# Preparation off VectorE, raw rows transposed, maxima sent in two halves, six score groups masked afterwards

## The chip, the cores and the metric

One Trainium2 chip, eight cores, one launch. Each core computes two of the sixteen sequences (256 tokens each, 512 tokens per core) with its own copy of all weights; the cores exchange nothing. The time is that of the slowest core, in device microseconds (us).

## What is computed

A decoder layer with pre-norm: self-attention with 16 heads of 8 channels and a second layer norm inside it, cross-attention to 64 context rows, and a mixture of 8 experts whose gates are an entmax over all experts, so every token goes through every expert.

```
x = x + attn(layernorm(x))        # causal softmax over 256 tokens, then layernorm * gamma + beta, then Wo
x = x + xattn(ctx, ctx, layernorm(x))   # one head of 128 channels, 64 keys, biases bq, bv, bo
x = x + ffn(layernorm(x))         # out = sum over e of gate_e * (relu(x W1_e + b1_e) W2_e + b2_e)
```

All of it is fp32. TensorE multiplies in a shorter format here, so every operand is split in a high half and the rest ("low half"), and a product is the sum of three: low weight with high rows, high with high, high weight with low rows.

## The kernel before

Five engines run one list of steps each, written out as tables of names in `PE_ORDER`, `ACT_ORDER`, `DVE_ORDER`, `POOL_ORDER` and `SP_ORDER`. An engine works off its list strictly in order; steps of different engines meet by semaphores. `QK.6@s+2` on TensorE (PE) is step QK number 6, its result goes to PSUM bank s, and two idle products (filler) run ahead of it. Banks s, t, w are double ones for MAX and SC; S, T, W are the second halves of these, m and y single. A step waits until the step before it in its bank has been read (`drained`), and a reader waits for `filled`. ScalarE is ACT, VectorE is DVE, GpSimd is POOL; SP only issues DMAs. Fillers that are written at F2 steps are not issued.

The first batch has the even, the second the odd numbers of T, S, N, R and WO, XS, PT, XO, BT 0 and 1; QK.0 to 7, MAX.0 to 5, SC.0 to 7 and PV.0, PV.1 are the first batch's, the rest the second's. The steps, in the order of the data:

- Preparation: `w4` splits four weight matrices, `cT` the context, `xwq` builds and splits the levelled query weight of cross-attention (`tilt` is its mean row), `wr` the router's, `gwo` the output weight times gamma, `w1.e` and `w2.e` the experts' weights: ACT makes the high half, POOL (or DVE) the low one. `kp`, `vp`, `ka`, `vo` are tables made of the context.
- `S.n` statistics on DVE (its last instruction makes var_eps), `R.n` POOL's power -0.5 (rstd), `N.n` normalising on DVE (ln), `T.n` transposes on PE, then high half on ACT and low half on DVE. n = 2 * which + batch; which is 0 before self-attention, 1 for the norm inside it (att), 2 before cross-attention (x1), 3 before the experts (x2).
- `QK` eight parts of queries and keys per batch (PE; high half ACT, stacked by DVE). `MAX` six groups of score maxima per batch (PE makes the scores with a causal mask, DVE reduces each). `MT` transposes the maxima, DVE splits them, SP writes them as rows into the stacks, so that the score product subtracts them.
- `SC` eight score groups per batch: two mask products (line 564), four score products (line 571), the exponential on ACT to prob. `PV` two groups of values per batch, `BT` back to tokens, att on DVE, `WO` and x1, `XS` context scores, `PT` and `XO` and x2.
- `LG` router logits, `TH` the entmax threshold on POOL (twenty small instructions), `GV` gates on DVE, `GT` transposed and spread by SP's DMAs to gate_b.
- `F1.c` and `F2.c`, c = 0 to 47: first and second product of a chunk of 128 hidden units (256 or 512 tokens wide). Chunks 0 to 11 are experts 0 to 2 for the first batch, 12 to 23 for the second, 24 to 39 experts 3 to 6 for both, 40 to 47 expert 7. ACT makes h_f and most h_hi, `FH` is a high half made by DVE, DVE makes every h_lo. `Y.u` weights a unit's result by its gate; some are read from PSUM by ACT first.

The instructions of POOL and DVE that a step waits for inside its own engine cost a wait of their own (`settle`).

## Time and profile before

| | |
|---|---|
| profiled execution | 123.3 us, its span 121.5 us (cores 120.6 to 121.5) |
| three executions | 123.2, 123.3 and 128.49 us |
| PE busy | 110.7 us, 91% of the span |
| DVE busy | 89.2 us, 73% |
| ACT busy | 78.9 us, 65% |
| POOL busy | 41.6 us, 34% |

The page shows the slowest of the eight cores. Busy shares are means over stages that have different limits: up to 23 us preparation and the first maxima, to 43 us attention of the first batch, to 65 us the steps that depend on each other up to the experts, then the experts. Matmuls are pipelined, so rows of PE overlap and a row is longer than the distance to the next one. Where a row stands for several instructions (x3), its duration is that of all of them together.

### The profile page before, as it was taken

The numbers are of one execution on the slowest core, as the hardware profiler recorded it, in microseconds if no ns is written. First come the engines' busy times: TensorE is split into PE (matmuls) and PEld (weight loads), VectorE is DVE, ScalarE is ACT, GpSimd is POOL, SyncE is SP. The second block draws the span as 40 slices with busy tenths as digits, with TensorE's granted clock in tenths as the row PEclk, the third lists the DMA queues.
The fourth block names the chain that finished last, engine by engine and source line by source line (L and its number), as shares of the span: only waits on it lengthen the run. The fifth ranks groups of instructions, "written<-read, shape, count | busy, mean of one in ns | idle before, by whom it ended". The sixth has DMA issues, their size and how long they took to land.

```text
span 121.5 us, 2572 instructions; the slowest of 8 cores (120.6 to 121.5 us)
## 1 busy us (share of the span) xinstructions
PE 110.7 (91%) x818; PEld 83.5 (69%) x826; DVE 89.2 (73%) x239; ACT 78.9 (65%) x175; POOL 41.6 (34%) x78
## 2 busy tenths in 40 slices
PE   6897799899999998997989995999999999999980
PEld 2256546696556665665659995899887887888960
DVE  1496999995993355436877887887987669989972
ACT  3456398998226656934124878669997794978950
POOL 7391000919999802200230884037810000000000
PEclk9999999999999999999999999999999999999997
DMA  1999994000000000000000000581002830000002
GB/s 42 247 241 310 322 329 187 0 13 0 0 5 0 5 11 0 0 0 5 0 0 0 3 5 0 121 203 24 0 8 55 201 89 0 0 5 3 0 0 86
DMA packets 4559, 7.67 MB, mean 63 GB/s; under 512 B 641, under 2 KB 3266, under 8 KB 4546
## 3 DMA queue, kind: packets, MB, share of 16 engines
...
q14 instruction: 6, 0.05, 0.1%
...
## 4 chain that ended last, share of the span: by engine, by line
PE 57%; DVE 17%; DMA 7%; POOL 7%; issue 5%; ACT 4%; SPq 1%; ACTq 0%; DVEq 0%
DMA w_in<-w 7%; PE psum L479 7%; PE psum L483 6%; PE psum L480 6%; DVE negmax L1046 6%; PE psum L719 5%; PE psum L590 5%; PE psum L717 5%; PE psum L716 5%; PE psum L571 4%; PE psum L564 3%; PE psum L547 2%; PE psum L742 2%; PE psum L541 2%; ACT h_hi L885 2%
## 5 line engine op out<-in xcount | busy, mean ns | idle before, releaser
L885 ACT ACTIVATE h_hi<-psum,par 128x256 fp32r<-128x256 f32 (+1 forms) x37 | 20.2, 545 | 10.0 <-PE psum L483 6.2
L886 ACT ACTIVATE h_f<-psum,par 128x256 f32<-128x256 f32 (+1 forms) x48 | 25.6, 556 | 1.0 <-PE psum L483 0.8
L1110 DVE TENSOR_TENSOR h_lo<-h_f,h_hi 128x256 fp32r<-128x256 f32 (+1 forms) x48 | 23.2, 510 | 3.9 <-ACT h_f L886 2.4
L742 PE MATMUL psum<-idle_bf 128*128 128x512 bf16 x51 | 15.6, 413 | 3.8 <-DVE stacks L1037 1.3
L837 ACT ACTIVATE prob<-psum 128x768 f32<-128x768 f32 x16 | 12.2, 811 | 7.3 <-PE psum L571 7.3
L479 PE MATMUL psum<-f_t,w_lo 128*128 128x256 f32 (+1 forms) x48 | 16.5, 344 | 0.0
L719 PE MATMUL psum<-h_lo,w_hi 128*128 128x256 f32 (+1 forms) x48 | 15.7, 326 | 0.2
L716 PE MATMUL psum<-h_hi,w_lo 128*128 128x256 f32 (+1 forms) x48 | 15.5, 322 | 0.0
L480 PE MATMUL psum<-f_t,w_hi 128*128 128x256 f32 (+1 forms) x48 | 15.3, 319 | 0.0
L717 PE MATMUL psum<-h_hi,w_hi 128*128 128x256 f32 (+1 forms) x48 | 15.3, 318 | 0.0
L1046 DVE TENSOR_REDUCE negmax<-psum 128x4 f32<-128x1024 f32 (+1 forms) x12 | 14.1, 1220 | 1.5 <-PE psum L547 1.5
L483 PE MATMUL psum<-f_t,w_hi 128*128 128x256 f32 (+1 forms) x48 | 15.3, 318 | 0.0
L414 POOL TENSOR_TENSOR w_lo<-w_in,w_hi 128x512 fp32r<-128x512 f32 x7 | 8.7, 1267 | 11.4 <-ACT w_hi L860 11.4
L409 POOL TENSOR_TENSOR rstd<-var_eps,minus_half 128x2 f32<-128x2 f32 x8 | 5.6, 698 | 20.4 <-DVE var_eps L935 20.3
L742 PEld LDWEIGHTS psum<-idle_bf 128*128 128x128 bf16 x58 | 5.5, 105 | 9.4 <-issue 1.9
L420 POOL TENSOR_TENSOR w_lo<-w_in,w_hi 128x512 fp32r<-128x512 f32 x8 | 10.0, 1273 | 2.5 <-ACT w_hi L865 2.5
L719 PEld LDWEIGHTS psum<-h_lo,w_hi 128*128 128x128 f32 x48 | 9.0, 188 | 1.6 <-DVE h_lo L1110 0.8
L479 PEld LDWEIGHTS psum<-f_t,w_lo 128*128 128x128 f32 x48 | 9.0, 188 | 1.1 <-ACT h_f L886 0.4
L716 PEld LDWEIGHTS psum<-h_hi,w_lo 128*128 128x128 f32 x48 | 9.0, 188 | 0.8 <-ACT h_f L886 0.2
L480 PEld LDWEIGHTS psum<-f_t,w_hi 128*128 128x128 f32 x48 | 9.1, 189 | 0.7
L483 PEld LDWEIGHTS psum<-f_t,w_hi 128*128 128x128 f32 x48 | 9.0, 188 | 0.7
L717 PEld LDWEIGHTS psum<-h_hi,w_hi 128*128 128x128 f32 x48 | 9.0, 188 | 0.7
...
## 6 DMA issues: line engine op xcount, KB each, us to landing
w_in<-w SPq DMA_DIRECT2D x8, 512.0 KB, 11.8
...
```

What stands on the lines that cost most here:

```text
L479: pe.matmul(dst, w[1], m[0], start=start, stop=False)
L480: pe.matmul(dst, w[0], m[0], start=False, stop=False)
L483: return pe.matmul(dst, w[0], m[1], start=False, stop=stop)
L716: pe.matmul(dst, w2_lo[:, k, :], h_hi[:, c % HB, t], start=(fb == 0), stop=False)
L717: pe.matmul(dst, w2_hi[:, k, :], h_hi[:, c % HB, t], start=False, stop=False)
L719: last = pe.matmul(dst, w2_hi[:, k, :], h_lo[:, c % HB, t], start=False, stop=(fb == FB - 1))
L742: pe.matmul(one[b], idle_bf[:, 0:P], idle_bf[:, :], start=True, stop=True)
L837: act.activation(pair_of_heads(n), wide[BANK["SC", n]][:, :, 0:3 * P], ACT.Exp)\
L885: act.activation(h_hi[:, c % HB, t], src, ACT.Relu, bias=bias).then_inc(hhi_made[True], 1)
L886: act.activation(h_f[:, c % HB, t], src, ACT.Relu, bias=bias).then_inc(free[BANK["F1", c]], 1)
L1046: dve.tensor_reduce(negmax[:, tile, :].rearrange("p (j g) -> p j g", g=NG)[:, j:j + 2, gs], wide[BANK["MAX", n]].rearrange("p j (g s) -> p ...
L1110: dve.tensor_tensor(h_lo[:, c % HB, t], h_f[:, c % HB, t], h_hi[:, c % HB, t], ALU.subtract)\
```

## The change

- **Off DVE.** w4's and cT's low halves, the factor `lift` and xwq go to POOL; the mean row (tilt) is accumulated by ACT. Beta leaves `lift`, comes in a product of its own (`bwo`) and is added to all of x_t by DVE.
- **Raw rows.** T.2 to T.5 transpose att and x1 as they are, not ln. N.2 to N.5 are gone. Their rstd is multiplied in afterwards: at x1 (WO's result times rstd plus x_t) and at the context scores (XS's result times rstd plus `ls`, the scores of the query bias, a new product). The means fall out, since the columns of these weights are levelled.
- **Maxima in two parts.** MT.0 to MT.3 instead of MT.0 and MT.1: a step takes three of six maxima groups, and only the high half of them is used, so DVE copies once; each goes by one DMA. A score group waits for its own half.
- **Six score groups without masks.** SC.1, 2, 4, 5, 6 and 10 are multiplied without the two mask products; POOL zeroes the later keys in prob after the exponential, and PV waits for POOL there.
- **Gates by expert.** A Y step waits for the spread gates of its expert, not of all eight.
- **New orders** on all engines; of the lists the rows below show three places. DVE makes 8 high halves (11 before), ACT reads 6 unit results ahead of Y (3 before).

```diff
-R.0 R.1 masks.0 w1.6 w2.2 w2.1 w2.6 w1.2 w1.3 w1.0 w2.0 w2.7 w2.4 w1.4 w1.1 w1.7 w2.3 w2.5 R.2 R.4 R.3 R.6 R.5
-TH.0 R.7 TH.1
+R.0 R.1 lift.0 cT.0 masks.0 w4.0 xwq.0 w1.1 w1.3 w1.4 w2.4 w1.5 w2.6 w2.2 w2.3 w1.2 w2.0 SC.1 w2.1 SC.2 SC.4
+SC.6 SC.5 SC.10 R.2 R.4 w1.0 w1.7 w2.5 R.6 R.3 R.5 TH.0 R.7 TH.1
...
+            def maxima(n):
+                b, pair = divmod(n, 2)
+                drained(sp, "MT", n)
+                at = 2 * ROWS * pair + 3
+                sp.dma_start(words(stacks[at:at + ROWS + 1:ROWS, 0, :, tokens(b)]), words(nm[:, pair, tokens(b)]))\
+                  .then_inc(nm_stacked[n], 16)
...
+            def later_keys_out(n):
+                drained(pool, "SC", n)
+                p = pair_of_heads(n)[:, :, 0:2 * P].rearrange("p j (c t) -> p j c t", t=P)
+                pool.affine_select(out=p, in_=p, compare_op=ALU.is_ge, fill=0.0, base=0,
+                                   pattern=[[0, 2], [0, 2], [1, P]], channel_multiplier=-1).then_inc(scores_cleared, 1)
+            def four_weights(_):
+                pool.wait_ge(w4_hi, 1)
+                pool.tensor_tensor(w4[:, 1, :], par[:, W_V:W_V + 4 * P], w4[:, 0, :], ALU.subtract).then_inc(w4_made, 1)
+            def lift_of_wo(_):
+                pool.wait_ge(par_loaded, 16)
+                pool.tensor_scalar(lift[:, :], par[:, GAMMA:GAMMA + 1], -1.0 / P, None, ALU.mult).then_inc(lift_made, 1)
+            def context_in(_):
+                pool.wait_ge(c_hi, 1)
+                pool.tensor_tensor(cT[:, 1, :], c_t[:, :], cT[:, 0, :], ALU.subtract).then_inc(c_made, 1)
+            def level_xwq(_):
+                w, level = par[:, W_XQ:W_XQ + P], tilt[:, 1:2].to_broadcast([P, E])
+                pool.wait_ge(tilt_made, 1)
+                mark(pool.tensor_tensor(xwq[:, 0, :], w, level, ALU.add))
+                mark(pool.tensor_tensor(level_q[:, :], w, level, ALU.add))
+                settle()
+                pool.tensor_tensor(xwq[:, 1, :], level_q[:, :], xwq[:, 0, :], ALU.subtract).then_inc(xwq_made, 1)
...
+                if which in (1, 2):
+                    drained(pe, ("BT", "WO")[which - 1], b)
+                    return transposes(dst, norm_input(which), tiles(b))
+                return transposes(dst, ln, tiles(b), lambda at: pe.wait_ge(normed[b], 2 * (which > 0) + at + 1))
...
+                bare = n in CLEARED
+                if not bare:
+                    for j in strips:
+                        pe.matmul(dst[:, j % 2, 0:2 * P].rearrange("p (c t) -> p c t", t=P), causal[:, 0, :],
+                                  ident_bf[:, :].unsqueeze(1).to_broadcast([P, 2, P]), start=True, stop=True)
+                pe.wait_ge(nm_stacked[2 * b + n % 2], 16)
...
+                        m = 4 * n + 2 * v + half
+                        if m in CLEARED:
+                            pe.wait_ge(scores_cleared, place(POOL_STEPS, "SC", m))
+                        else:
+                            drained(pe, "SC", m)
...
+            def output_of_beta(_, dst):
+                pe.wait_ge(par_loaded, 16)
+                return pe.matmul(dst[:, 0:E], par[:, BETA:BETA + 1].to_broadcast([P, P]), par[:, W_O:W_O + P],
+                                 start=True, stop=True)
+            def scores_of_bias(_, dst):
+                drained(pe, "kp", 0)
+                bias = par[:, XBQ:XBQ + 1].to_broadcast([P, P])
+                pe.matmul(dst[:, 0:B * C], bias, words(kp[:, 0, :]), start=True, stop=False)
+                return pe.matmul(dst[:, 0:B * C], bias, words(kp[:, 1, :]), start=False, stop=True)
...
+            def tilt_of_xwq(_):
+                act.wait_ge(par_loaded, 16)
+                act.activation(level_q[:, :], par[:, W_XQ:W_XQ + P], ACT.Copy, scale=-1.0 / P, accum_out=tilt[:, 1:2])\
+                   .then_inc(tilt_made, 1)
...
+                for k in tiles(b):
+                    last = act.activation(cp[:, k, b * C:(b + 1) * C], c_scores[:, k, :],
                                           ACT.Exp, bias=cmax[:, k:k + 1], accum_out=csum[:, k:k + 1])
-                last.then_inc(free[BANK["XS", b]], 1)
+                last.then_inc(cp_made[b], 1)
...
+            def residual_base(_):
+                filled(dve, "bwo", 0)
+                dve.tensor_tensor(x_t[:, :, :], x_t[:, :, :],
+                                  one[BANK["bwo", 0]][:, 0:E].unsqueeze(1).to_broadcast([P, NT, E]), ALU.add)\
+                   .then_inc(free[BANK["bwo", 0]], 1)
...
+            def maxima_high(n):
+                b, pair = divmod(n, 2)
+                filled(dve, "MT", n)
+                dve.tensor_copy(nm[:, pair, tokens(b)], one[BANK["MT", n]][0:H // 2, 0:S]).then_inc(free[BANK["MT", n]], 1)
...
-                dve.tensor_tensor(x1[:, k, :], x_t[:, k, :], one[BANK["WO", b]][:, 0:S].rearrange("p (k e) -> p k e", e=E),
-                                  ALU.add).then_inc(free[BANK["WO", b]], 1)
+                drained(dve, "bwo", 0)
+                dve.wait_ge(rstd_made[b], 2)
+                for at, k in enumerate(tiles(b)):
+                    ins = dve.scalar_tensor_tensor(out=x1[:, k, :], in0=one[BANK["WO", b]][:, at * E:(at + 1) * E],
+                                                   scalar=rstd[:, 1, k:k + 1], in1=x_t[:, k, :], op0=ALU.mult, op1=ALU.add)
+                ins.then_inc(free[BANK["WO", b]], 1)
...
+                dve.wait_ge(rstd_made[b], 3)
+                drained(dve, "ls", 0)
+                for at, k in enumerate(tiles(b)):
+                    ins = dve.scalar_tensor_tensor(out=c_scores[:, k, :], in0=one[BANK["XS", b]][:, at * C:(at + 1) * C],
+                                                   scalar=rstd[:, 2, k:k + 1], in1=level_s[:, b * C:(b + 1) * C],
+                                                   op0=ALU.mult, op1=ALU.add)
+                ins.then_inc(free[BANK["XS", b]], 1)
+                drained(dve, "XS", b)
+                dve.tensor_reduce(cmax[:, 2 * b:2 * b + 2], c_scores[:, 2 * b:2 * b + 2, :], AX.X, ALU.max,
+                                  negate=True).then_inc(cmax_made[b], 1)
...
-                        dve.wait_ge(g_spread[b], 16 * NE)
+                        dve.wait_ge(g_spread[b][e], 16)
```

POOL, from its weights' low halves (w_lo) to the third rstd, before:

```order
L420 TENSOR_TENSOR w_lo<-w_in,w_hi 128x512 x3
L414 TENSOR_TENSOR w_lo<-w_in,w_hi 128x512 x3
L420 TENSOR_TENSOR w_lo<-w_in,w_hi 128x512 x3
L414 TENSOR_TENSOR w_lo<-w_in,w_hi 128x512 x3
L420 TENSOR_TENSOR w_lo<-w_in,w_hi 128x512 x2
L409 TENSOR_TENSOR rstd<-var_eps,minus_half 128x2 x5
```

The same engine in the changed kernel, from the tenth weight on (lines 444 and 450 subtract, 410 clears, 439 is rstd):

```order
L450 TENSOR_TENSOR w_lo<-w_in,w_hi 128x512
L410 AFFINE_SELECT prob<-prob 128x2x256
L450 TENSOR_TENSOR w_lo<-w_in,w_hi 128x512
L410 AFFINE_SELECT prob<-prob 128x2x256 x5
L439 TENSOR_TENSOR rstd<-var_eps,minus_half 128x2 x2
L444 TENSOR_TENSOR w_lo<-w_in,w_hi 128x512 x2
L450 TENSOR_TENSOR w_lo<-w_in,w_hi 128x512
L439 TENSOR_TENSOR rstd<-var_eps,minus_half 128x2 x3
```

Six clears came in, the first one ahead of the last early weight, and three weights moved behind the first batch's rstd of x1 (R.2, R.4).

PE, from SC.2 to the group MAX.8 ahead of SC.4, before (541 and 547 are mask and scores of MAX, 564 and 571 those of SC, 590 is PV):

```order
L564 MATMUL psum<-ident_bf,causal 128x256 x2
L571 MATMUL psum<-stacks 128x2x128 x2
L571 MATMUL psum<-stacks 128x128 x2
L541 MATMUL psum<-causal,ident_bf 128x512 x2
L547 MATMUL psum<-stacks 128x128 x8
L541 MATMUL psum<-causal,ident_bf 128x2x128 x2
L547 MATMUL psum<-stacks 128x256 x4
L564 MATMUL psum<-ident_bf,causal 128x256 x2
L571 MATMUL psum<-stacks 128x2x128 x2
L571 MATMUL psum<-stacks 128x128 x2
```

The changed kernel, from SC.2 (no mask in front of it) to MAX.9 (575 and 581 are MAX, 601 and 608 SC, 591 the transposed maxima, 794 fillers):

```order
L575 MATMUL psum<-causal,ident_bf 128x2x128 x2
L581 MATMUL psum<-stacks 128x256 x4
L794 MATMUL psum<-idle_bf 128x512 x2
L601 MATMUL psum<-ident_bf,causal 128x256 x2
L608 MATMUL psum<-stacks 128x2x128 x2
L608 MATMUL psum<-stacks 128x128 x2
L794 MATMUL psum<-idle_bf 128x512
L591 MATMUL psum<-ident,negmax 8x128 x2
L575 MATMUL psum<-causal,ident_bf 128x2x128 x2
L581 MATMUL psum<-stacks 128x256 x4
L575 MATMUL psum<-causal,ident_bf 128x512 x2
L581 MATMUL psum<-stacks 128x128 x8
```

SC.2's masks are gone, and a transposition of maxima (MT.2) with two fillers around SC.3 stands between the second batch's third and fourth group of maxima.

DVE, the second batch's maxima, before:

```order
L1046 TENSOR_REDUCE negmax<-psum 128x2x2 x2
L1046 TENSOR_REDUCE negmax<-psum 128x8
L1046 TENSOR_REDUCE negmax<-psum 128x2x2
L1046 TENSOR_REDUCE negmax<-psum 128x8
L1046 TENSOR_REDUCE negmax<-psum 128x2x2
L1053 CAST nm<-psum 16x256
L1055 TENSOR_TENSOR nm<-psum,nm 16x256
L999 SCALAR_TENSOR_TENSOR ka<-psum,ka 128x128
```

The changed kernel (1085 reduces, 1053 is w1.6's low half, 1093 copies transposed maxima):

```order
L1085 TENSOR_REDUCE negmax<-psum 128x2x2
L1085 TENSOR_REDUCE negmax<-psum 128x8
L1085 TENSOR_REDUCE negmax<-psum 128x2x2
L1053 TENSOR_TENSOR w_lo<-w_in,w_hi 128x512
L1093 CAST nm<-psum 8x256
L1085 TENSOR_REDUCE negmax<-psum 128x2x2 x2
L1085 TENSOR_REDUCE negmax<-psum 128x8
L1093 CAST nm<-psum 8x256
L1039 SCALAR_TENSOR_TENSOR ka<-psum,ka 128x128
```

The copies of the maxima are one instruction each, and the first of them stands, behind a weight, in the middle of the reductions.

## Rows read from the trace of the kernel before

**Rows 1.** Windows: length; busy PE, PEld, DVE, ACT, POOL; clock; DMA:

```profile
65.00:77.00 12.00, 10.62 (x83) 9.92 (x85) 9.54 (x38) 9.38 (x27) 6.31 (x21) 1.00 0.01 3
77.00:90.00 13.00, 12.98 (x98) 12.26 (x97) 10.85 (x35) 11.36 (x29) 6.32 (x20) 1.00 0.35 82
90.00:118.00 28.00, 27.89 (x146) 23.14 (x145) 23.38 (x45) 22.00 (x43) 0.00 (x0) 1.00 0.16 39
```

**Rows 2.** Timeline of PE (start us, us, line, operation; releaser): fillers, F1.0, F1.12:

```profile
1.18 6.34 PE L742 MATMUL psum<-idle_bf 128*128 128x512 bf16 x15 [1.18 <-DVE idle_bf L918]
...
65.06 0.38 PE L479 MATMUL psum<-f_t,w_lo 128*128 128x256 f32 x1
...
77.27 0.28 PE L479 MATMUL psum<-f_t,w_lo 128*128 128x256 f32 x1
```

**Rows 3.** Timeline of DVE, whole execution:

```profile
6.10 0.60 DVE L941 TENSOR_SCALAR ln<-x_t,mv,rstd 128x128 f32<-128x128 f32 x2
...
8.53 0.92 DVE L941 TENSOR_SCALAR ln<-x_t,mv,rstd 128x128 f32<-128x128 f32 x2
...
9.44 0.68 DVE L955 TENSOR_TENSOR w<-par,w 128x512 fp32r<-128x512 f32 x1
...
13.20 0.28 DVE L972 TENSOR_REDUCE tilt<-par 128x1 f32<-128x128 f32 x1
...
15.28 1.22 DVE L1046 TENSOR_REDUCE negmax<-psum 128x4 f32<-128x1024 f32 x1
...
19.27 3.48 DVE L1046 TENSOR_REDUCE negmax<-psum 128x8 f32<-128x1024 f32 x3
...
24.75 0.48 DVE L1037 SCALAR_TENSOR_TENSOR stacks<-part_hi,lo_k,psum 128x256 fp32r<-128x256 f32 x1
...
28.28 0.87 DVE L1037 SCALAR_TENSOR_TENSOR stacks<-part_hi,par,psum 128x256 fp32r<-128x256 f32 x2
...
35.40 2.36 DVE L1046 TENSOR_REDUCE negmax<-psum 128x8 f32<-128x1024 f32 x2 [0.22 <-PE psum L547]
...
59.14 0.60 DVE L1093 SCALAR_TENSOR_TENSOR x<-psum,crec,x 128x128 f32<-128x128 f32 x2
```

**Rows 4.** Chain that ended last (start us, us, what), around attention:

```profile
33.53 0.33 PE psum L564 x2
...
36.11 0.32 PE psum L564 x2
...
43.28 0.60 PE psum L600 x4
...
44.29 0.42 DVE att L1066
...
46.93 0.59 PE psum L503 x2
```

**Rows 5.** Waits, longest first (us in total, times, longest):

```profile
ACT w_hi L860 <- DMA w_in<-w: 1.1, 1, 1.1
```

**Rows 6.** Timeline of SP, the second weight matrix:

```profile
5.25 2.89 SPq L340 DMA_DIRECT2D w_in<-w  x4
```

**Rows 7.** The page's DMA issues (KB each, median us to landing):

```profile
w_in<-w SPq DMA_DIRECT2D x8, 512.0 KB, 11.8
```

**Rows 8.** Timeline of POOL, whole execution:

```profile
3.04 0.64 POOL L385 TENSOR_SCALAR_AFFINE_SELECT causal<-causal 128x512 bf16<-128x512 bf16 x1
...
8.75 0.55 POOL L401 MEMSET cp<- 128x512 f32 x1
21.26 1.27 POOL L414 TENSOR_TENSOR w_lo<-w_in,w_hi 128x512 fp32r<-128x512 f32 x1 [11.96 <-ACT w_hi L860]
...
80.99 0.42 POOL L441 TENSOR_SCALAR moments<-excess 128x16 f32<-128x16 f32 x1 [6.28 <-DVE excess L1132]
...
88.43 0.25 POOL L428 TENSOR_TENSOR mass<-halves 128x2 f32<-128x2 f32 x1
```

**Rows 9.** Timeline of ACT, an expert's high half:

```profile
72.64 0.47 ACT L885 ACTIVATE h_hi<-psum,par 128x256 fp32r<-128x256 f32 x1 [0.52 <-PE psum L719]
```

More of the change, by code:

```diff
@@ L137, in place @@
     return [s[1] for s in steps if s[0] == name].index(n) + 1
+CLEARED = [s[1] for s in POOL_STEPS if s[0] == "SC"]
 HI_BY_DVE = [s[1] for s in DVE_STEPS if s[0] == "FH"]
@@ L340, in _ @@
                 sp.dma_start(w2_in[:, 8 * k:8 * k + 8, :], w2[:, 8 * k:8 * k + 8, :]).then_inc(w2_loaded[k], 16)
-            def maxima(b):
-                for r in range(2):
-                    if r == 0:
-                        sp.wait_ge(nm_hi_made, place(DVE_STEPS, "MT", b))
-                    else:
-                        drained(sp, "MT", b)
-                    sp.dma_start(words(stacks[3 + 4 * r:P:ROWS, 0, :, tokens(b)]), words(nm[:, r, tokens(b)]))\
-                      .then_inc(nm_stacked[b], 16)
+            def maxima(n):
[4 more added lines that the diff above has]
+                  .then_inc(nm_stacked[n], 16)
             def spread_gates(b):
@@ L550, in max_scores, with maxima_transposed @@
                 return last
-            def maxima_transposed(b, dst):
-                for kind in range(6):
-                    drained(pe, "MAX", 6 * b + kind)
-                return [pe.transpose(dst[0:H, at * P:(at + 1) * P], negmax[:, k, :], ident[:, :])
+            def maxima_transposed(n, dst):
+                b, pair = divmod(n, 2)
+                for kind in range(3):
+                    drained(pe, "MAX", 6 * b + 2 * kind + pair)
+                heads = slice(pair * H // 2, (pair + 1) * H // 2)
+                return [pe.transpose(dst[0:H // 2, at * P:(at + 1) * P], negmax[:, k, heads], ident[:, :])
                         for at, k in enumerate(tiles(b))][-1]
@@ L573, in scores @@
                                          stacks[r, 0, g, b * S + q0:b * S + q0 + w],
-                                         start=False, stop=True, skip_group_check=True)
+                                         start=bare, stop=True, skip_group_check=not bare)
                 return last
@@ L802, in norm_hi @@
                 filled(act, "T", n)
-                dst, src = norm_rows(which)[:, 0, tokens(b)], one[BANK["T", n]][:, 0:S]
-                if which in (1, 2):
-                    ins = act.activation(dst, src, ACT.Identity, bias=1.0)
-                else:
-                    ins = act.activation(dst, src, ACT.Copy)
-                ins.then_inc(hi_made[b], 1)
+                act.activation(norm_rows(which)[:, 0, tokens(b)], one[BANK["T", n]][:, 0:S], ACT.Copy)\
+                   .then_inc(hi_made[b], 1)
             def part_high(n):
@@ L1168, in unit_weighed @@
                 dve.tensor_tensor(acc[:, t], acc[:, t], y, ALU.add).then_inc(summed, 1)
-            parts = {"S": statistics, "N": normalise, "wqk": query_key_weights, "w4": four_weights, "wr": router_weights,
-                     "cT": context_in, "xwq": level_xwq, "gwo": lifted_wo, "T": norm_lo, "lok": max_rows_of_keys,
+            parts = {"S": statistics, "N": normalise, "wqk": query_key_weights, "wr": router_weights,
+                     "gwo": lifted_wo, "bwo": residual_base, "T": norm_lo, "lok": max_rows_of_keys,
                      "w1": w1_rest, "w2": w2_rest, "QK": part_stacked,
-                     "MAX": maxima, "MT": maxima_split, "BT": attention, "WO": residual_1, "XS": context_maxima,
+                     "MAX": maxima, "MT": maxima_high, "BT": attention, "WO": residual_1, "XS": context_maxima,
                      "PT": context_lo, "XO": residual_2, "FH": hidden_hi, "F1": hidden_lo, "LG": logits, "GV": gates,
@@ L1184, in _ @@
             multiplied(dve, NC - 1)
[L1185 removed]
+            dve.wait_ge(g_spread[B - 1][e], 16)
             dve.wait_ge(summed, u - 1)
```

137 lines of the change are left out of this document (52 added, 85 removed).

## The prediction

> **What bounds the kernel now.** I read the windows by stage first, then the chain of waits, then the timelines of DVE, PE, POOL and ACT where the chain touches them. The profiled execution took 123.3 us, which is also the median of the three runs shown; its span is 121.5 us, so 1.8 us lie outside the span, and I keep those.
>
> From 90 to 118 us PE is busy 27.89 of 28.00 us, from 77 to 90 us 12.98 of 13.00 [rows 1]. There the expert layers run on PE without a gap, and only two things help: less work for PE, or an earlier start. F1.0 starts at 65.06 us; F1.12, the first product that needs the second batch's rows, starts at 77.27 us [rows 2]. Everything before is preparation and attention, in three pieces. Up to 22.75 us (19.27 + 3.48) VectorE's reductions of the first batch's maxima end last [rows 3]. From 28 to 43 us the chain stays on PE: a round of one score group and two maxima takes 2.58 us (33.53 to 36.11), of which 0.33 us are the two mask products [rows 4]. From 43.28 us on the first batch's dependent steps count: between the end of att (44.29 + 0.42 = 44.71 us) and its transposes (46.93 us) lie 2.2 us of statistics, POOL's power and the normalisation [rows 4].
>
> **Stage 1, to about 28 us.** I walk the new order of each engine with the durations of the rows. Ahead of T.0 stands one more filler; the first 15 took 6.34 us, 0.42 each, so the start is 0.4 us later [rows 2]. Off VectorE go w4's low half (0.68 us) and xwq's five instructions (13.20 to 15.28, less two query parts of 0.4: 1.3 us), and cT's, as short as one of those (0.3) [rows 3]. ScalarE no longer waits 1.1 us for the first weights between two query parts [rows 5]: w1's steps come later in its order. The reductions start at 14.3 us instead of 15.28. They cost 1.13 us each (three in 3.48, the last of them 1.22), and the first MT copy and T.1's low half, 0.4 each as other 128x256 instructions, now stand between the six [rows 3]: 14.3 + 6.85 + 0.8 = 21.95 us, 0.8 us earlier. But then VectorE has gwo, the new bwo (0.7, as w4's 128x512) and the second MT copy (0.4) to do; gwo is 0.85 (22.75 to 24.75, less T.1 and the two old MT instructions). Its next query part starts at 24.25 us; it was 24.75 [rows 3]. ScalarE could not serve it earlier: w2.1 now stands ahead of T.1, w2's first transfer is issued at 5.25 us and such a transfer lands 11.8 us later [rows 6, 7], so ScalarE stands from 13.5 to 17.1 us, and its ten further weight steps end at 23.8 us. With eight parts at 0.4 us and short waits the last ends at 27.9 us instead of 29.15 (28.28 + 0.87) [rows 3]. Gain 1.25 us.
>
> **Stage 2, 28 to 43 us.** Five of the first batch's eight score groups lose their masks: 5 x 0.33 = 1.6 us of PE [rows 4]. Yet the reductions, begun at 28.9 us, end at 38.1 by my walk (37.76 before, 35.40 + 2.36 [rows 3]): MT.2 sits between them and holds bank s until it is copied, w1.6 (0.7, as w4) stands on VectorE ahead of that copy, and the last three maxima find their banks late. So the 1.25 us are lost again. PV.1 starts at 41.05 us after ls (0.45, new), MT.3 and ka; vo and SC.8 have moved ahead of BT.0. BT.0 starts at 43.2 us; it was 43.28 [rows 4]. **Gain up to here: 0.1 us.**
>
> The clears are POOL's new work, and no row has one of 128x512 fp32. Nearest are 0.64 us (affine select, 128x512 bf16) and 1.27 us (w's subtraction, two inputs, fp32) [rows 8]; nothing speaks for less than 0.64. I take 0.65, since instruction and element count are the same. POOL starts its weights at 19.4 us, has done ten by 32.65, and SC.2's clear ends at 35.2; PV.0 comes up on PE at 36.1. SC.6 and SC.5 are exponentiated by 38.7 and 39.4 us, their clears end at 39.4 + 0.65 = 40.05 us, and PV.1 comes up at 41.05 anyway: hidden. At 1.27 us a clear PV.1 could start at 38.7 + 2 x 1.27 = 41.25, 0.2 us late, and PV.0 0.3.
>
> One thing speaks against w1.6 at its place. Two normalising instructions of VectorE took 0.92 us instead of 0.60 while POOL's memset of cp (0.55 us from 8.75) ran [rows 3, 8]. The Trainium skill ("SBUF — State Buffer", SBUF: two separate sides) says that a VectorE instruction with two inputs in SBUF and a GpSimd instruction that reads SBUF exclude each other for the whole instruction; w1.6 has two such inputs, and POOL's weights and clears run there without a break. By that rule w1.6 waits for a whole subtraction of POOL, and the sum would be up to 0.2 us more. By the row it waits 0.3 us. That is covered: after the maxima PE has vo (0.9 us) ahead of SC.7, the first step that needs the last reduction's bank. The sum goes by the row, with 0.
>
> **Stage 3, 43 to 65 us: where the gain is.** T.2 and T.4 transpose att and x1 as they are; statistics and rstd run beside them and are needed only at x1 and at the scaled context scores. T.2 is now held by PE's queue (SC.9 to SC.11) and starts at 45.55 us instead of 46.93 [rows 4]. T.2's halves, SC.12, SC.13 and WO.0 bring x1 to 48.9 us, although x1 now takes two instructions (0.60, as x2's [rows 3]) instead of one of 0.4. R.2 on POOL stands behind SC.10's clear and ends at 47.3 us; WO.0 ends at 48.25: hidden by 1 us. T.4 no longer waits for rstd and ln: 49.65 us. XS.0, the rescaling (0.5, two small instructions, new), the maxima (0.3) and the exponentials (0.7) end at 53.85 us; the two PV groups (2.9 us) lie beside that. BT.1 starts at 54.3, x2 is complete at 57.65 (before 59.14 + 0.60 = 59.74 [rows 3]). S.6, R.6 and N.6 stay; T.6 starts at 60.1, its low half no longer stands behind S.5's statistics (0.9 us), and F1.0 starts at 62.65 us instead of 65.06 [rows 2]. **Gain: 2.4 us.** POOL's three late weights (w1.0, w1.7, w2.5) run from 51.4 to 55.2 us, between R.4 and R.6; nobody waits for them there.
>
> **Stage 4, the experts.** The second batch's chain gains alike: its T.3 and T.5 lose the same two waits, XS.1 gets 0.5 us of rescaling. F1.12 starts at 75.0 us instead of 77.27 [rows 2]. After it PE's products are the same but for 0.2 us of fillers and one product done ahead. One place loses: GV.1 needs POOL's TH.1, which takes 7.7 us (80.99 to 88.68 [rows 8]). The second logits end at 79.1 us on VectorE, TH.1 at 86.9; GV.1 now stands one chunk later, but VectorE reaches it at 85.0 and stands there, with the low halves from F1.23 on behind it. PE meanwhile has F1.24 to F1.26 and F2.20 to F2.22 and misses F1.23's low half only from 87.7 to 88.1 us: 0.4 us, between 0 and 1.9. Gates by expert shorten VectorE's waits for gate_b, but PE has no gap there to close [rows 1]: 0. Y.10 moves ahead of the last two low halves, so the last unit's result no longer stands behind it, but those halves do: 0.
>
> **Sum.** -2.4 (F1.0 and F1.12 earlier) + 0.4 (GV.1) = -2.0 us: span 119.5, time **121.3 us**, 1.6% less.
>
> **Rivals.**
> - *More: stage 2 keeps what stage 1 gained.* If MT.2 and w1.6 fall into gaps, the reductions end 1 us earlier, and so does all behind: 120.3. For it: PE loses 1.6 us of masks there. Against: VectorE must do six reductions, a weight and two copies, and bank s waits.
> - *Less: ScalarE becomes the bound of the first chunks.* Three high halves of the first twelve chunks come back to it, at most 0.47 us each [rows 9], 1.4 us, where it was busy 9.38 of 12.00 us [rows 1]. By my count it reaches T.7 between 73.2 and 73.9 us, when N.7 (73.4) is done; if it comes 1.4 us later, so do F1.12 and the end: 122.7.
> - *No gain or slower: POOL's queue.* Clears, weights and rstd share one queue. From 1.2 us a clear on PV.1 waits for SC.5's clear, and each 0.1 us more costs 0.2; at 2.2 us (38.7 + 4.4 = 43.1 instead of 41.05) the whole gain is gone: 123.3 and above; from 3.4 us on it is slower by 2%. Against: the 0.64 us of the bf16 row [rows 8]. In this case the masks have not left the path at all, only moved from PE to POOL.
>
> **How the numbers follow.** Forecast 0.5, more 0.2, less 0.2, POOL 0.1. A measurement of this kernel tells about 2% from no change: below 120.8 or above 125.8. Faster is most of "more" (0.17) and the forecast's lower edge (0.12), since a walk over four engines may be off by 0.5 us in a stage: 0.29. Slower is the far half of POOL's case: 0.05. Same: 0.66. The range goes from somewhat below "more" to just under POOL's break-even: 119.9 to 123.2.
>
> **What would show it.** Right: BT.0's transposes near 43.2 us; T.2 starting before R.2's power ends; F1.0 near 62.7; F1.12 near 75.0; no gaps of PE behind it but for about 0.4 us near 88; clears near 0.65 us. Wrong: PE waiting for POOL's prob ahead of PV.0 or PV.1; x1 waiting for rstd; ScalarE without gaps ahead of T.7 while PE has some; reductions that don't start near 14.3 us.

## The result: 119.3 us, 4 us less, twice the gain predicted

The changed kernel takes 119.3 us (median; 119.2 to 119.4) against 123.2 and 123.3 before: a ratio of 0.964 with a 95% interval of 0.955 to 0.974. Its profiled execution took 119.21 us, of which 117.5 are the span, so 1.7 us lie outside it (1.8 before). The forecast was 121.3, with a range from 119.9: the direction was right and the size half of what came. Times here and below are medians of the executions in the faster of two states; in the slower one (124.8 us, one of four here) a core shows a lower granted clock.

| | before | predicted | after |
|---|---|---|---|
| first reduction on VectorE | 15.28 | 14.3 | 14.15 |
| last reduction ends | 37.76 | 38.1 | 38.44 |
| BT.0 (back to tokens) | 43.28 | 43.2 | 43.06 |
| T.2 (att transposed) | 46.93 | 45.55 | 44.88 |
| F1.0 | 65.06 | 62.65 | 61.64 |
| F1.12 | 77.27 | 75.0 | 73.93 |
| span | 121.5 | 119.5 | 117.5 |

BT.0 stands here as the chain of waits has it; in the timeline it starts 0.07 us earlier.

The timeline of PE in the changed kernel (start us, us, line, operation, idle before and its releaser). L601 are masks of score groups and L608 their products, L575 and L581 those of the maxima, L631 is PV.0, L641 BT.0, L533 a transpose, L509 at 61.64 F1.0, at 73.93 F1.12, L771 at 114.04 the last product:

```profile
27.36 0.39 PE L601 MATMUL psum<-ident_bf,causal 128*128 128x256 bf16 x2
27.68 0.53 PE L608 MATMUL psum<-stacks 32*128 32x256 f32 x8
28.16 0.39 PE L575 MATMUL psum<-causal,ident_bf 128*128 128x256 bf16 x2
...
29.78 0.66 PE L581 MATMUL psum<-stacks 32*128 32x128 f32 x8
30.28 0.41 PE L608 MATMUL psum<-stacks 32*128 32x256 f32 x4
30.62 0.39 PE L575 MATMUL psum<-causal,ident_bf 128*128 128x256 bf16 x2
...
35.55 0.38 PE L581 MATMUL psum<-stacks 32*128 32x256 f32 x2
35.56 0.38 PE L608 MATMUL psum<-stacks 32*128 32x256 f32 x2
...
35.98 1.51 PE L631 MATMUL psum<-prob,v_t 128*32 128x256 f32 x32
37.41 0.46 PE L608 MATMUL psum<-stacks 32*128 32x256 f32 x8
...
42.99 0.66 PE L641 MATMUL psum<-ident,attT 128*128 128x128 f32 x4
43.48 0.38 PE L601 MATMUL psum<-ident_bf,causal 128*128 128x256 bf16 x2
43.79 0.46 PE L608 MATMUL psum<-stacks 32*128 32x256 f32 x8
44.18 0.39 PE L601 MATMUL psum<-ident_bf,causal 128*128 128x256 bf16 x2
44.51 0.44 PE L608 MATMUL psum<-stacks 32*128 32x256 f32 x4
44.88 0.44 PE L533 MATMUL psum<-ident,att 128*128 128x128 f32 x2
...
48.75 0.44 PE L533 MATMUL psum<-ident,x 128*128 128x128 f32 x2
...
61.64 0.39 PE L509 MATMUL psum<-f_t,w_lo 128*128 128x256 f32 x1
...
73.93 0.28 PE L509 MATMUL psum<-f_t,w_lo 128*128 128x256 f32 x1
...
86.87 0.28 PE L769 MATMUL psum<-h_hi,w_hi 128*128 128x256 f32 x1
87.19 0.39 PE L771 MATMUL psum<-h_lo,w_hi 128*128 128x256 f32 x1
...
114.04 0.31 PE L771 MATMUL psum<-h_lo,w_hi 128*128 128x256 f32 x1
```

T.2 starts without idle time behind SC.11: it no longer waits for a normalised row, as it did for 0.38 us in the kernel before. Look at the eight products at 43.79: SC.9 and SC.10 together take 0.39 us until the next mask starts, where the four of SC.11 alone take 0.37 (44.51 to 44.88). The bare group took next to no time of its own. In the kernel's code a group with an even number uses the first half of PE's 128 rows and one with an odd number the second half, and here the two groups lie in different halves. The same holds for SC.1 behind SC.0 (eight products in 0.48 us, from 27.68), for SC.5 behind SC.6 (0.39 us, from 37.41 to vo's product at 37.80) and for SC.4, whose products start beside those of MAX.9 (35.55) and end with them: 0.43 us for both. The counterexample is SC.2. It has no mask either, but lies in the same half as MAX.6 ahead of it, and takes 0.34 us of its own (30.28 to 30.62). The forecast had not seen that.

The timeline of VectorE in the changed kernel (answers to [rows 3]; L1085 are the reductions, L1012 is wr, L1053 w1.6, L1112 x1, L1236 the last unit):

```profile
14.15 4.61 DVE L1085 TENSOR_REDUCE negmax<-psum 128x4 f32<-128x1024 f32 x4
...
23.36 0.97 DVE L1012 SCALAR_TENSOR_TENSOR wr<-par,wr 128x8 fp32r<-128x8 f32 x1
...
29.03 1.23 DVE L1085 TENSOR_REDUCE negmax<-psum 128x4 f32<-128x1024 f32 x1 [0.92 <-PE psum L581]
...
32.75 0.75 DVE L1053 TENSOR_TENSOR w_lo<-w_in,w_hi 128x512 fp32r<-128x512 f32 x1
...
36.09 2.35 DVE L1085 TENSOR_REDUCE negmax<-psum 128x4 f32<-128x1024 f32 x2 [0.67 <-PE psum L581]
...
47.55 0.61 DVE L1112 SCALAR_TENSOR_TENSOR x<-psum,rstd,x_t 128x128 f32<-128x128 f32 x2 [0.98 <-ACT prob L890]
...
114.39 0.48 DVE L1236 SCALAR_TENSOR_TENSOR y_sb<-psum,par,gate_b 128x256 f32<-128x256 f32 x1 [0.48 <-PE psum L771]
```

And POOL's clears (L410) and R.2 (L439), where [rows 8] had only neighbours of the clear:

```profile
32.90 1.11 POOL L410 TENSOR_SCALAR_AFFINE_SELECT prob<-prob 128x512 f32<-128x512 f32 x1
...
35.20 0.64 POOL L410 TENSOR_SCALAR_AFFINE_SELECT prob<-prob 128x512 f32<-128x512 f32 x1
...
45.90 0.64 POOL L410 TENSOR_SCALAR_AFFINE_SELECT prob<-prob 128x512 f32<-128x512 f32 x1 [5.79 <-ACT prob L890]
46.51 0.72 POOL L439 TENSOR_TENSOR rstd<-var_eps,minus_half 128x2 f32<-128x2 f32 x1
```

A clear takes 0.64 us, as estimated. The one of 1.11 us ran beside w1.6 on VectorE (32.75 to 33.50); on core 6 it was the other way round, the clear took 0.65 us and w1.6 1.30.

Where the 4.0 us of the span lie: F1.12 starts 3.34 us earlier; from there to the end of PE's last product it is 40.42 us instead of 40.84 (77.27 to 118.11), 0.42 less; and the rest of the span is 3.15 us instead of 3.39, 0.24 less.

### The profile page after: what moved, and what is told of

Read it like the earlier page. It is cut to its first block, busy times and chain, and to the rows that moved or that the text cites. A ratio compares the mean times of both kernels' runs of the same rounds, so it can differ in the third digit from the quotient of the medians.

```text
span 117.5 us, 2598 instructions; the slowest of 8 cores (116.4 to 117.5 us)
## 1 busy us (share of the span) xinstructions
PE 110.2 (94%) x825; PEld 83.0 (71%) x825; DVE 87.3 (74%) x228; ACT 81.3 (69%) x184; POOL 47.3 (40%) x89
## 4 chain that ended last, share of the span: by engine, by line
PE 65%; DVE 15%; ACT 9%; DMA 4%; issue 3%; POOL 1%; ACTq 0%; DVEq 0%
PE psum L509 8%; PE psum L513 7%; PE psum L510 7%; PE psum L771 6%; DVE negmax L1085 6%; PE psum L769 6%; PE psum L768 6%; PE psum L631 5%; PE psum L794 4%; DMA x_t<-x 4%; PE psum L608 4%; PE psum L533 3%; PE psum L601 2%; ACT prob L890 2%; ACT h_f L943 2%
## 5 line engine op out<-in xcount | busy, mean ns | idle before, releaser
L942 ACT ACTIVATE h_hi<-psum,par 128x256 fp32r<-128x256 f32 (+1 forms) x40 | 22.1, 552 | 7.7 <-PE psum L513 4.0
L943 ACT ACTIVATE h_f<-psum,par 128x256 f32<-128x256 f32 (+1 forms) x48 | 26.3, 561 | 0.6 <-PE psum L513 0.6
L794 PE MATMUL psum<-idle_bf 128*128 128x512 bf16 x59 | 20.4, 430 | 2.3 <-DVE idle_bf L975 1.2
L509 PE MATMUL psum<-f_t,w_lo 128*128 128x256 f32 (+1 forms) x48 | 16.6, 346 | 0.0
L771 PE MATMUL psum<-h_lo,w_hi 128*128 128x256 f32 (+1 forms) x48 | 15.6, 324 | 0.2 <-DVE h_lo L1158 0.2
L1085 DVE TENSOR_REDUCE negmax<-psum 128x4 f32<-128x1024 f32 (+1 forms) x12 | 14.1, 1216 | 2.1 <-PE psum L581 2.1
L439 POOL TENSOR_TENSOR rstd<-var_eps,minus_half 128x2 f32<-128x2 f32 x8 | 5.7, 714 | 11.9 <-DVE var_eps L992 11.8
L444 POOL TENSOR_TENSOR w_lo<-w_in,w_hi 128x512 fp32r<-128x512 f32 x7 | 8.9, 1280 | 3.6 <-ACT w_hi L917 3.6
L771 PEld LDWEIGHTS psum<-h_lo,w_hi 128*128 128x128 f32 x48 | 9.0, 188 | 1.3 <-DVE h_lo L1158 0.6
L509 PEld LDWEIGHTS psum<-f_t,w_lo 128*128 128x128 f32 x48 | 9.1, 190 | 0.8
L450 POOL TENSOR_TENSOR w_lo<-w_in,w_hi 128x512 fp32r<-128x512 f32 x7 | 8.8, 1273 | 0.0
```

The lines of the kernel that those rows point to most:

```text
L509: pe.matmul(dst, w[1], m[0], start=start, stop=False)
L771: last = pe.matmul(dst, w2_hi[:, k, :], h_lo[:, c % HB, t], start=False, stop=(fb == FB - 1))
L794: pe.matmul(one[b], idle_bf[:, 0:P], idle_bf[:, :], start=True, stop=True)
L942: act.activation(h_hi[:, c % HB, t], src, ACT.Relu, bias=bias).then_inc(hhi_made[True], 1)
L943: act.activation(h_f[:, c % HB, t], src, ACT.Relu, bias=bias).then_inc(free[BANK["F1", c]], 1)
L1085: dve.tensor_reduce(negmax[:, tile, :].rearrange("p (j g) -> p j g", g=NG)[:, j:j + 2, gs], wide[BANK["MAX", n]].rearrange("p j (g s) -> p ...
```

## Experiments

Each kernel was timed on one chip with the kernel before; ratios are to it. Cores begin up to 1 us apart, so stretches are compared that begin and end on one core, from the first mask of SC.0 (27.36 above) or from BT.0; unless a core is singled out they agree on all eight cores within 0.05 us. The expectations are quoted as they were recorded.

**The changed kernel once more.**

> The changed kernel once more, as the mark for the runs beside it. From its first profile: 119.3 us, F1.0 at 61.6 us, T.2 at 44.9 us, BT.0 at 43.0 us.

119.5 us, ratio 0.967 (0.960 to 0.974). BT.0 at 43.2, T.2 at 45.1, F1.0 at 61.8 us.

**All masks back.** POOL clears nothing:

```diff
-... w2.0 SC.1 w2.1 SC.2 SC.4 SC.6 SC.5 SC.10 R.2 R.4 ...
+... w2.0 w2.1 R.2 R.4 ...
```

> The changed kernel, but all sixteen score groups get their mask products on PE again and POOL clears none. Theory of the pairs: besides 0.33 us a mask, a bare group whose four products lie in the other half of PE's rows runs beside the group ahead of it, which saves about another 0.37 us; there are two such pairs (SC.6 with SC.5, SC.9 with SC.10). Six masks and two pairs are 2.7 us, of which the reductions of the maxima hide up to 1 us in the stage from 28 to 43 us: T.2 later by 1.7 to 2.4 us, time 121.0 to 121.7 us. Theory of the prediction: masks cost 0.33 us each, and what the stage from 28 to 43 us saves is lost again to the reductions, so only SC.10's mask counts: BT.0 later by at most 0.2 us, T.2 by 0.3 to 0.5 us, time 119.6 to 119.8 us.

122.7 us, ratio 0.995 (0.991 to 0.999): 3.2 us of the gain are gone. The timeline of PE on core 7, whose clock stayed at 2.4 GHz there (core 2 of this execution ran at 1.2 GHz for some 3.4 us from 41.6 on), SC.0's mask, BT.0 and T.2:

```profile
26.99 0.39 PE L601 MATMUL psum<-ident_bf,causal 128*128 128x256 bf16 x2
...
45.11 0.66 PE L641 MATMUL psum<-ident,attT 128*128 128x128 f32 x4
...
47.69 0.44 PE L533 MATMUL psum<-ident,att 128*128 128x128 f32 x2
```

From SC.0 to BT.0 it is 18.12 us instead of 15.63, to T.2 20.70 instead of 17.52, to F1.0 (64.38) 37.39 instead of 34.28. The six masks cost 2.5 us up to BT.0, 3.2 up to T.2 and 3.1 up to F1.0: above the upper end of the theory of the pairs, and more than six masks at 0.33 us, 2.0. The kernel before, on the core of its page:

```profile
27.97 0.40 PE L564 MATMUL psum<-ident_bf,causal 128*128 128x256 bf16 x2
...
43.21 0.66 PE L600 MATMUL psum<-ident,attT 128*128 128x128 f32 x4
```

That stretch took 15.24 us. So with all masks in place the new order has 2.9 us more in it than the old one: SC.8 (0.70), now ahead of BT.0, ls (0.55), MT.2 (0.22), four fillers (0.9) and some waits. The masks paid for 2.5 of these.

**One mask back.** SC.10 leaves POOL's order:

```diff
-SC.6 SC.5 SC.10 R.2 R.4
+SC.6 SC.5 R.2 R.4
```

> The changed kernel with the mask of one group, SC.10, back on PE; POOL clears the other five. Theory of the pairs: SC.10 takes 0.70 us of PE instead of nothing beyond SC.9's, so T.2 starts at 45.6 us instead of 44.9, F1.0 0.7 us later, 120.0 us. Theory of the mask alone: 0.33 us, T.2 at 45.2 us, 119.6 us. Theory that T.2 has slack behind att: no change, 119.3 us.

119.7 us, ratio 0.969 (0.961 to 0.977). PE on core 2, the same place:

```profile
42.64 0.66 PE L641 MATMUL psum<-ident,attT 128*128 128x128 f32 x4
...
43.45 0.44 PE L608 MATMUL psum<-stacks 32*128 32x256 f32 x4
43.82 0.39 PE L601 MATMUL psum<-ident_bf,causal 128*128 128x256 bf16 x2
44.14 0.44 PE L608 MATMUL psum<-stacks 32*128 32x256 f32 x4
...
45.21 0.44 PE L533 MATMUL psum<-ident,att 128*128 128x128 f32 x2
```

From BT.0 to T.2 it is 2.57 us instead of 1.89: this one mask costs 0.68 us, not 0.33. Its products take 0.38 us of their own as soon as the mask stands between them and SC.9's. The times alone (0.2 us apart, where cores begin up to 1 us apart) could not have told it.

**Transposes wait for rstd.**

```diff
                     drained(pe, ("BT", "WO")[which - 1], b)
+                    pe.wait_ge(rstd_made[b], which + 1)
                     return transposes(dst, norm_input(which), tiles(b))
```

> The changed kernel, but the transposes T.2 to T.5 wait until POOL has made rstd, as the transposes of normalised rows had to. Theory of the raw rows (they carry the gain from 43 us on): T.2 starts behind R.2 at 47.3 us instead of 44.9, T.4 behind R.4 another 1.6 us later than it would, so F1.0 3 to 4 us later and the time 122.3 to 123.3 us, the whole gain gone. Rival (the work put between, SC.12 to SC.15, WO.0 and the PV groups, covers the wait; the gain is from other parts): F1.0 at most 1 us later, time 119.3 to 120.3 us.

135.4 to 136.0 us in all four executions, far beyond either expectation. T.2 starts at 47.62 us, as computed, but the clock falls with it. Windows of the slowest core (window and length; busy PE first, granted clock behind POOL's column):

```profile
43.00:47.60 4.60, 2.20 (x24) 1.48 (x25) 1.65 (x7) 2.79 (x5) 1.32 (x2) 0.89 0.00 0
47.60:52.00 4.40, 4.38 (x22) 3.21 (x22) 0.44 (x2) 2.67 (x4) 0.00 (x0) 0.50 0.01 4
52.00:56.00 4.00, 3.25 (x22) 1.67 (x24) 1.98 (x8) 2.16 (x4) 1.91 (x3) 0.50 0.00 0
```

PE stood for 2.41 us ahead of T.2; behind it the clock was 0.50, that is 1.2 GHz (0.50 to 0.61 on all eight cores in the second window), and all that follows took longer. So the run mixes the wait with its consequence.

**The same wait for the first batch, with fillers under it.** The edit above with `if b == 0:` ahead of the wait, and

```diff
-T.2@m ... T.4@t
+T.2@m+11 ... T.4@t+8
```

> The changed kernel with the wait for rstd at the first batch's T.2 and T.4 alone, and with 11 and 8 filler products ahead of them (some 0.21 us each), so that PE has work while it waits and its clock should stay at 2.4 GHz. Theory: what raw rows are worth in the new order at the full clock: T.2 at 47.3 us instead of 44.9, T.4 another 1.6 us later, F1.0 4.0 us later, at 65.7 us, 123.3 us. Rival: the loss of the run without fillers is the wait itself, and the clock only follows it: F1.0 near 76 us again.

124.0 us, ratio 1.006 (1.002 to 1.009): no faster than before. On core 1, where BT.0 starts at 43.05, PE shows

```profile
44.95 2.55 PE L796 MATMUL psum<-idle_bf 128*128 128x512 bf16 x11
47.43 0.41 PE L533 MATMUL psum<-ident,att 128*128 128x128 f32 x2
...
51.18 1.90 PE L796 MATMUL psum<-idle_bf 128*128 128x512 bf16 x8
52.92 0.41 PE L533 MATMUL psum<-ident,x 128*128 128x128 f32 x2
...
65.79 0.38 PE L509 MATMUL psum<-f_t,w_lo 128*128 128x256 f32 x1
```

Counted from BT.0 the wait costs 2.5 us at T.2, 4.1 at T.4 and 4.1 at F1.0 at the full clock (1.00 from 44 to 54 us on all eight cores). The fillers did not set these starts: R.2 ended at 47.28 and R.4 at 52.77 on POOL, 0.15 us ahead of T.2 and T.4, as long as R.2 ended ahead of T.2 in the run without fillers (47.47 and 47.62). The new order has nothing between these steps that could cover the wait.

**Raw rows alone, in the old order.**

```diff
-S.2 N.2 w1.5 T.2 WO.0 S.4 N.4 T.4 ... S.3 PT.0 N.3 XO.0 ... T.6 N.5 LG.0
+S.2 w1.5 T.2 WO.0 S.4 T.4 ... S.3 PT.0 XO.0 ... T.6 LG.0
...
+                if which in (1, 2):
+                    drained(pe, ("BT", "WO")[which - 1], b)
+                    return transposes(dst, norm_input(which), tiles(b))
```

> The kernel before, in its own order, with raw rows alone: T.2 to T.5 transpose att and x1 as they are, the four normalisations N.2 to N.5 go, and x1 is formed with rstd. It leaves out the correction of the weights for the rows' means and the rescaling of the context scores. Theory (raw rows and the new order pay only together): T.2 starts 0.4 us earlier, held by SC.8 to SC.11 ahead of it on PE, T.4 stays behind PV.2, and F1.0 comes 0.4 to 1.0 us earlier, 122.3 to 122.8 us. Rival (the raw rows carry the gain by themselves): F1.0 2.4 us earlier or more, 120.8 us or less.

122.3 us, ratio 0.992 (0.989 to 0.995). Counted from BT.0, T.2 starts 0.2 us earlier than before (3.50 us behind it instead of 3.72), T.4 0.4 and F1.0 0.7 (21.16 instead of 21.85). Since this kernel leaves out the rescaling, which took VectorE 0.5 us in the changed one (0.48 at 51.45), 0.7 is the most that raw rows give here. The old order keeps SC.8 to SC.11 ahead of T.2 and PV.2 ahead of T.4; the wait was partly covered there, and so is what removing it could give.

**Clears done twice.**

```diff
+                mark(pool.affine_select(out=p, ...))
+                settle()
                 pool.affine_select(out=p, ...).then_inc(scores_cleared, 1)
```

> The changed kernel with every clear done twice, one behind the other, so 1.28 us of POOL a group. By the prediction's POOL case: PV.1 0.2 us late, PV.0 0.3, time 119.6 us. By the trace of the changed kernel, where the clear of SC.2 ended 0.14 us ahead of PV.0: PV.0 waits for it and starts 1.1 us later, SC.6 and SC.5 come up behind it, their clears end near 42.4 us, PV.1 1.6 us later than 40.9, time 120.9 us.

122.4 us at best. In the profiled execution core 1 ran at 1.2 GHz up to 30 us, ahead of the first clear; so I read the others, which span 117.9 to 120.1 us. PE of core 0, at PV.0's second half and at PV.1:

```profile
37.41 0.86 PE L634 MATMUL psum<-prob,v_t 128*32 128x256 f32 x16 [0.49 <-POOL prob L413]
...
42.36 1.51 PE L634 MATMUL psum<-prob,v_t 128*32 128x256 f32 x32 [0.66 <-POOL prob L413]
...
44.50 0.66 PE L644 MATMUL psum<-ident,attT 128*128 128x128 f32 x4
```

From SC.0 (27.45) to BT.0 it is 17.05 us instead of 15.63, 1.4 more. The prediction's POOL case was the right mechanism, but its price at 1.28 us a clear (0.2 to 0.3 us) was too small: it had left out that a late PV.0 also delays SC.6 and SC.5, whose clears come next.

**Common gates and the late Y.10.**

```diff
-                        dve.wait_ge(g_spread[b][e], 16)
+                        for each in range(NE):
+                            dve.wait_ge(g_spread[b][each], 16)
...
-F1.45 Y.10 F1.46 F1.47
+F1.45 F1.46 F1.47 Y.10
```

> The changed kernel with two of its last edits undone: every unit waits for all experts' gates again, and Y.10 stands behind the last two low halves on VectorE. Theory: gates by expert are worth nothing, since PE has no gap there; Y.10's place is worth 0.25 us, as the last unit's multiplication starts 0.04 us after PE's last product instead of 0.33: 119.55 us, and the span from PE's last product to the end 0.25 us longer. By the prediction's step (both worth nothing): 119.3 us.

125.25 us, ratio 1.016 (1.010 to 1.023): 5 us lost, against both expectations. VectorE of the slowest core, at Y.0 and Y.3:

```profile
81.48 0.42 DVE L1208 TENSOR_TENSOR y_sb<-y_sb,gate_b 128x256 f32<-128x256 f32 x1 [1.57 <-DMA gate_b<-gT]
...
96.75 0.42 DVE L1208 TENSOR_TENSOR y_sb<-y_sb,gate_b 128x256 f32<-128x256 f32 x1 [4.47 <-DMA gate_b<-gT]
```

While VectorE stands, the low halves behind Y.3 are late, PE waits 0.92 and 2.02 us for them (at 82.75 and 98.29), and from 98 to 104 us its mean clock is 0.72. Four cores kept a mean clock above 0.99; they span 120.6 to 121.1 us, some 3.5 us more than the eight of the next run (median 117.4), so about 3.5 us are the waits and the rest is the clock.

**Y.10 alone.** The second half of that diff.

> The changed kernel with Y.10 alone put back behind the last two low halves on VectorE. Theory: PE's last products and the start of the last unit's multiplication lie 0.3 us further apart, as before, and the time is 0.26 us longer, 119.6 us, which the profile shows and the times can hardly tell. By the prediction's step: 0, 119.3 us.

119.7 us, ratio 0.970 (0.965 to 0.975). The last product ends at 114.32 us (113.93 + 0.39) and the last unit's multiplication starts at 114.65, 0.33 us behind; in the changed kernel 0.04. Y.10's place is worth 0.29 us.

**Gates by expert alone, in the old order.** The four lines of the change that make, signal and await g_spread[b][e].

> The kernel before with one part of the change alone: each expert's gates get their own signal. Theory: in the old order nothing is gained, since VectorE waited only 0.7 us for gates there (ahead of Y.3) and PE had no gap: 123.2 us; the 5 us that the common signal cost in the new order are then the price of the new order's early units, not a gain of the signal by itself. Rival: the signal alone gains 1 us or more.

123.4 and 124.7 us; the first, profiled, has spans of 120.5 to 121.6 us, as before. The signal by itself gives nothing; it is what lets Y.3 stand 3.7 us behind GT.1 (91.13 and 87.42) where it stood 8.0 before (99.10 and 91.07).

**Weights out of the way of the second maxima.**

```diff
-SC.0 w2.5 SC.1 V.1 w1.6 SC.2 SC.3 SC.4
+SC.0 SC.1 SC.2 V.1 SC.3 w2.5 w1.6 SC.4
...
-MAX.6@t+1 SC.2@w MAX.8@s SC.3@w+2 MT.2@s+1 MAX.11@t
+MAX.6@t SC.2@w MAX.8@s SC.3@w MAX.11@t MT.2@s
```

> An order of our own from the changed kernel: on ScalarE the high halves of w2.5 and w1.6 move from ahead of the exponentials of SC.1 and SC.2 to behind those of SC.3, on POOL w2.1 moves behind SC.5's clear, on VectorE w1.6 behind ka, MAX.11 moves ahead of MT.2, and four fillers on PE go. Theory (these weights hold up the maxima of the second batch): the last reduction ends near 36.5 us instead of 38.4, BT.0 starts 1.0 us earlier, F1.0 at 60.6 us, 118.3 us. Rival (PE's own work sets the stage from 28 to 43 us): 0.4 to 0.6 us from the fillers alone, 118.8 us. Rival (the fillers held the clock): some cores fall to 1.2 GHz there, and the time rises by 1 us or more.

No gain. The six reductions do take 7.7 us instead of 9.4, but BT.0 comes only 0.65 us earlier (14.98 us behind SC.0 instead of 15.63), less than the four fillers took (0.9): PE's own work sets most of this stage, and VectorE's reductions do not. Seven cores span 116.0 to 117.3 us; core 0 took 120.0. Its windows:

```profile
32.00:36.00 4.00, 4.00 (x26) 2.17 (x24) 2.77 (x4) 1.91 (x4) 2.62 (x4) 0.67 0.00 0
36.00:40.00 4.00, 4.00 (x46) 2.15 (x48) 2.33 (x2) 0.93 (x2) 0.64 (x1) 0.50 0.01 2
```

In each of its four timed executions (121.7 to 127.7 us) at least one core had a mean clock of 0.966 or less. That these fillers hold the clock would fit, but it is not shown: I did not try the order with them.

**Two orders of our own, and both.** In stage 1 w2.1 moves behind w1.7 on ScalarE and wr behind ka on VectorE; in the chain R.2 ahead of SC.10's clear, T.2's copy ahead of SC.10's exponentials, WO.0 ahead of SC.13, and the second half shown below.

> An order of our own from the changed kernel: on ScalarE the high half of w2.1, which stood 3 to 4.5 us for its transfer, moves from ahead of T.1 to behind w1.7, and on VectorE the low half of wr moves from ahead of kp to behind ka. Theory: wr took 0.31 to 0.97 us in the changed kernel, 0.16 before, because POOL's subtractions run beside it; away from them it takes 0.16 us again, and with ScalarE free the next query part starts 0.5 to 0.8 us earlier than 24.5 us; F1.0 0.5 to 0.8 us earlier, 118.6 us. Rival (the six reductions and the instructions behind them set that stage alone): at most 0.2 us.

> An order of our own from the changed kernel in the chain of the first batch: R.2 ahead of SC.10's clear on POOL, T.2's high half ahead of SC.10's exponentials on ScalarE, WO.0 ahead of SC.13 on PE; PV.2's copy ahead of XS.0's exponentials on ScalarE, PT.0's low half ahead of the second batch's att and XO.0 ahead of S.3 on VectorE. Theory: x1 0.5 us earlier, x2 another 0.8 us, F1.0 at 60.4 to 60.9 us, 118.0 to 118.5 us. Rival: the second batch's chain, which loses its place, is late at F1.12 and PE waits there: no gain in the time.

> Both orders of our own together. Theory: the gains add up, 117.2 to 117.9 us. Rival: a shorter chain leaves PE with more waiting in the stage from 50 to 62 us, the clock of some core falls to 1.2 GHz there, and the time is 120 us or more.

120.1, 120.5 and 120.3 us; ratios 0.972, 0.974 and 0.975, none faster than the changed kernel. In the first, wr takes 0.16 us again on all eight cores, but VectorE then waits 0.60 us for ScalarE's next query part (23.76). In the second, the stretch from XS.0 to the first logits falls from 9.9 to 9.2 us, and that from T.2 to T.4 grows from 3.9 to 4.2. In the third the slowest core's clock lay at 0.60 and 0.55 from 48 to 52 us, and from T.2 to F1.0 it needed 17.98 us where the others needed 16.43: the rival's case, on one core of eight.

**The half that helped.**

```diff
-T.4 XS.0 PV.2 PV.3 PT.0
+T.4 PV.2 XS.0 PV.3 PT.0
...
-XS.0 BT.1 PT.0 S.3 XO.0 S.6 T.3
+XS.0 PT.0 BT.1 XO.0 S.6 S.3 T.3
```

> An order of our own from the changed kernel, of the two orders of the chain only the second half: PV.2's copy ahead of XS.0's exponentials on ScalarE, PT.0's low half ahead of the second batch's att and XO.0 ahead of S.3 on VectorE. In the run with both halves the stretch from XS.0 to the first logits took 9.2 us instead of 9.9, and that from T.2 to T.4 4.2 instead of 3.9. Theory: this half alone keeps the 0.65 us: F1.0 at 61.0 us, 118.7 us. Rival: what F1.0 gains is spent in waits ahead of F1.12 or behind: 119.3 us.

119.1 us (118.6 to 119.7), ratio 0.965 (0.960 to 0.969). PE of core 0, at XS.0 and at the first logits:

```profile
50.04 0.30 PE L651 MATMUL psum<-ka,t_t 128*128 128x64 f32 x1
...
59.25 0.25 PE L733 MATMUL psum<-wr,f_t 128*128 128x16 f32 x1 [0.16 <-DVE f_t L1049]
```

That is 9.2 us, where the changed kernel took 9.9 (50.55 to 60.42). The eight cores have a median span of 116.2 us against 117.3 in the changed kernel's second run, and from T.2 to F1.0 all eight need 16.1 us instead of 16.75, so the 0.65 us are there on every core; the slowest core, which began at 15.4 us with its first reduction instead of 13.5 to 14.0, takes most of them back. It beats the kernel before clearly and the changed kernel by less than these runs tell apart.

## Why the prediction was right in direction and too small

The forecast missed 2.0 us: 1.0 up to F1.0, 0.1 from there to F1.12, and 0.9 behind F1.12.

**Bounds and stage 1: right within 0.3 us.** Reductions from 14.15 us (14.3 forecast), the sixth ends at 21.7 (21.95), the last query part at 28.1 (27.9). Not foreseen: wr, moved beside POOL's weights, took 0.97 us instead of 0.16.

**Stage 2: right in sum by luck, wrong in the reason.** BT.0 came within 0.2 us. "So the 1.25 us are lost again" was right of the reductions, which ended at 38.44; but they did not set the stage. With c_act they end 1.7 us sooner and BT.0 gains 0.65; with all masks back BT.0 loses 2.5. PE sets it. The masks were worth 2.5 us there, not 1.6, and the new order spent them on PE: SC.8, ls, MT.2 and fillers. The forecast charged the loss to VectorE instead, and the two errors cancelled. (It also counts vo among the steps that moved ahead of BT.0; vo stood there before, only SC.8 moved.)

**The step that failed: the price of a mask.** "Five of the first batch's eight score groups lose their masks: 5 x 0.33 = 1.6 us of PE", and likewise SC.10 ahead of T.2. The five measured 2.5, SC.10 0.68, all six 3.1 of the 4.0 us at F1.0. The term lacked that a bare group's products run beside those of the group ahead, when they use the other half of PE's rows. Of F1.0's 1.0 us beyond the forecast, 0.2 us are there at BT.0 and another 0.46 between BT.0 and T.2, of which SC.10's mask is 0.35. The remaining 0.35 us, between T.2 and F1.0, I did not take apart.

**Raw rows: mechanism right.** T.2 and T.4 no longer wait, and R.2 (ends 47.23) is ready before x1 (47.55), though by 0.3 us behind WO.0's end (47.51) and not by 1 as forecast. In the new order the wait is worth 4.1 us, in the old one 0.7 at most: the parts do not add up, each is worth what the order around it leaves uncovered. For the same reason the 3.1 us of the masks and the 4.1 of the raw rows exceed the 4.0 in all: each was measured with the other in place.

**Stage 4: three terms wrong.** GV.1's wait was forecast at 0.4 us of PE; PE lost 0.2 (86.87 to 87.19, where products start 0.12 apart). The one product done ahead (0.35 us) was noted and left out of the sum, as were 0.2 us of fillers. F1.12 to PE's last product came 0.42 us shorter, where the sum had it 0.27 longer (0.13 of these only because the sum takes 2.4 us for F1.12, whose own forecast is 2.27). These terms make up about half of the 0.7 us between; the rest stays open. Y.10 was set at 0 and brought 0.29. Gates by expert at 0 was right in the old order; its reason, "PE has no gap there to close", failed, since the new order stands on that signal with 5 us.

**The rivals.** ScalarE bound nothing ahead of F1.12: PE has no idle time ahead of T.7 (72.55) or behind it. POOL's queue is near its edge, as b1 shows, but 0.64 us a clear stayed hidden. Beside w1.6 the forecast let VectorE wait 0.3 us; on seven cores it was POOL's clear that waited. The range failed because its lower edge allowed for more gain in stage 2 alone, and gave no other price to a mask than the one read from rows in which every group had one.
